# Second attention layer: VectorE adds the mask, the maximum becomes the exponential's bias, and the norms' steps take other slots

## What was changed

In the second layer the four mask matmuls of a unit are gone. VectorE copies the scores out of PSUM while it adds the mask, takes the maximum from the copy in SBUF, and makes a bias for each head from it. ScalarE takes one exponential per head with that bias. In all layers the pieces of the projections take other slots, and one operation on VectorE goes behind its score unit. The steps of both norms take other slots, the post norm ahead of the pre norm, with a tile of its own for each sum, and the end of the pre norm goes from ScalarE to GpSimd. New weights are loaded in several slots rather than in one.

```diff
--- before.py
+++ after.py
...
@@ -405,7 +404,7 @@
         def load_at(layer, kind, m):
             return FIRST + NEXT * (layer - 1) + 2 * ORDER.index(kind) + m
 
-        LOAD_AT = {-2: {5: [("v", 0), ("v", 1), ("k", 0), ("k", 1), ("q", 0)]}, -1: {2: [("q", 1)], 7: [("o", 0), ("o", 1)]}, 0: {}}
+        LOAD_AT = {-2: {1: [("v", 0)], 2: [("v", 1)], 3: [("k", 0)], 4: [("k", 1)], 6: [("q", 0)]}, -1: {2: [("q", 1)], 6: [("o", 0)], 7: [("o", 1)]}, 0: {}}
         HIGH_AT = {-2: {9: [("v", 0)], 10: [("v", 1)]}, -1: {3: [("k", 0)], 4: [("k", 1), ("q", 0)], 5: [("q", 1)]}, 0: {6: [("o", 0)], 7: [("o", 1)]}}
         LOW_AT = {-2: {0: [("v", 0), ("v", 1)]}, -1: {0: [("k", 0), ("k", 1), ("q", 0), ("q", 1)]}, 0: {0: [("o", 0), ("o", 1)]}}
 
...
@@ -473,7 +473,7 @@
 
         def pieces_of(i):
             fills = fills_of(i)
-            spans = [2, 1, 1, 2, 2] + ([2, 2, 2, 2, 2, 1, 1] if len(fills) == 10 else [1, 1, 1, 1, 2, 1, 1])
+            spans = [2,2,1,1,2,2,2,2,2,2,1,1] if len(fills) == 10 else [2,2,1,1,1,2,2,1,1,1,1,1]
             pieces, at = [], 0
             for n in spans:
                 pieces.append([(fills[m // 2], m % 2) for m in range(at, at + n)])
@@ -531,7 +531,7 @@
             before = [] if isinstance(i, int) and i == 0 else ["ot1"]
             if lay(i) == 0:
                 return before + ["coh", "vsum0", "ot0", "vsum1"]
-            return before + (["pre"] if pre(i) else []) + (["post"] if post(i) else []) + ["ot0"]
+            return before + (["post"] if post(i) else []) + (["pre"] if pre(i) else []) + ["ot0"]
 
         def b_turn(i, name):
 
@@ -547,7 +547,7 @@
 
             if not isinstance(n, int):
                 return n - 17 + 1 if kind == 0 else n - 16
-            turns = [(m, i) for i in range(ALL) for m, yes in ((1, pre(i)), (0, post(i))) if yes]
+            turns = [(m, i) for i in range(ALL) for m, yes in ((0, post(i)), (1, pre(i))) if yes]
             return turns.index((0, n + 1) if kind == 0 else (1, n - 2))
 
         def landing(n):
@@ -704,20 +704,16 @@
                 c, b = divmod(u, NB)
                 m = c // 2
                 n = UNITS * i + u
-                masked = lay(i) == 1
                 if positive(n):
                     pe.wait_ge(shift_done, n)
                 if u % 4 == 0:
                     pe.wait_ge(a_free[0], a_done(i, ("k", m)))
                     pe.wait_ge(a_free[1], a_done(i, ("q", m)))
-                if masked:
-                    for h in range(4):
-                        nc.tensor.matmul(bank_s[:, h, :], k["ident_b"][:], k["mask"][:], start=True, stop=False)
                 at = slice(b * P, (b + 1) * P)
                 for step, (q_t, k_t) in enumerate(((qh, kh), (qh, kl), (ql, kh))):
                     for h in range(4):
                         rows = slice(HD * h, HD * (h + 1))
-                        mm = nc.tensor.matmul(bank_s[:, h, :], q_t[rows, c, at], k_t[rows, c, at], start=step == 0 and not masked, stop=step == 2)
+                        mm = nc.tensor.matmul(bank_s[:, h, :], q_t[rows, c, at], k_t[rows, c, at], start=step == 0, stop=step == 2)
                 mm.then_inc(s_full, 1)
 
             def weigh_values(i, u):
@@ -771,7 +767,7 @@
 
                 pe.wait_ge(b_free, b_turn(i, ("post", "pre")[kind]))
                 pe.wait_ge(sum_step, 2 * (norm_turn(kind, n) + 1))
-                nc.tensor.matmul(bank_b[:, 0:T], k["ones"][:], quarter, start=True, stop=True).then_inc(b_full, 1)
+                nc.tensor.matmul(bank_b[:, 0:T], k["ones"][:], quarter[kind], start=True, stop=True).then_inc(b_full, 1)
 
             for pieces in pieces_of(-1):
                 for fill, part in pieces:
@@ -792,10 +788,10 @@
                         coherence(i, s - 3)
                     if s == 6 and lay(i) == 0:
                         sum_values(i, 0)
-                    if s == 5 and pre(i):
-                        norm_sum(i, 1, i + 2)
                     if s == 8 and post(i):
                         norm_sum(i, 0, i - 1)
+                    if s == (9 if post(i) else 8) and pre(i):
+                        norm_sum(i, 1, i + 2)
                     if s == 10:
                         turn_output(i, 0)
                     at_last = s == 0 and isinstance(i, int) and i % G == 0
@@ -881,6 +877,12 @@
 
             def exponentials(i, u):
                 n = UNITS * i + u
+                if lay(i) == 1:
+                    act.wait_ge(bias_ready, UNITS * local(i) + u + 1)
+                    for h in range(4):
+                        last = nc.scalar.activation(shifted[:, u % 2, h], shifted[:, u % 2, h], ACT.Exp, bias=exp_bias[:, u % 2, h:h + 1], scale=SCALE)
+                    last.then_inc(exp_done, 1)
+                    return
                 act.wait_ge(shift_done, n + 1)
                 nc.scalar.activation(shifted[:, u % 2], shifted[:, u % 2], ACT.Exp, bias=k["lift"][:, 0:1], scale=SCALE).then_inc(exp_done, 1)
 
@@ -914,17 +916,6 @@
             def second_values(p, b):
                 act.wait_ge(v_rest, NB * p + b + 1)
                 nc.scalar.activation(v2[:, b, :, 0:HD], vr[:, b].rearrange("p (h d) -> p h d", h=H), ACT.Copy).then_inc(v_second, 1)
-
-            def norm_end(n, m):
-
-                if m == 0:
-                    act.wait_ge(norm_step[1], 2 * local(n) + 2)
-                for c in (2 * m, 2 * m + 1):
-                    for b in range(NB):
-                        part = xf[:, c, b * P:(b + 1) * P]
-                        last = nc.scalar.activation(part, part, ACT.Identity, bias=bt[1][:, c, b:b + 1], scale=gt[1][:, c, b:b + 1])
-                if m == 1:
-                    last.then_inc(x_normed, 1)
 
             def high_x(n):
                 if lay(n) == 2:
...
@@ -969,6 +957,9 @@
                         high_x(i + 1)
                     if s < UNITS:
                         exponentials(i, s)
+                    if s == 0:
+                        for b in range(NB):
+                            first_values(i, b)
                     if s == 1:
                         for b in range(NB):
                             second_values(i, b)
@@ -979,15 +970,13 @@
                         nc.scalar.activation(ce[:], cz[:], ACT.Exp, scale=-1.0).then_inc(coh_e, 1)
                     if s < UNITS:
                         high_probs(i, s)
-                    if s == 2 and pre(i):
+                    if s == (6 if post(i) else 4) and pre(i):
                         act.wait_ge(x_loaded, 16 * (i + 3))
                         squares(norm_turn(1, i + 2), landing(i + 2))
-                    if s == 5 and pre(i):
-                        deviation(i, 1, i + 2)
                     if s == 8 and post(i):
                         deviation(i, 0, i - 1)
-                    if s in (9, 10) and pre(i):
-                        norm_end(i + 2, s - 9)
+                    if s == (9 if post(i) else 8) and pre(i):
+                        deviation(i, 1, i + 2)
                     new_weights(i, s)
 
             iterate(act, body)
@@ -1037,7 +1026,22 @@
                     last = nc.vector.tensor_tensor(low[:, 2 * m:2 * m + 2, :], src, f32(high[:, 2 * m:2 * m + 2, :]), ALU.subtract)
                 last.then_inc(a_free[bk], 1)
 
+            def mask_scores(i, u):
+
+                n = UNITS * i + u
+                turn = UNITS * local(i) + u + 1
+                dve.wait_ge(s_full, n + 1)
+                dve.wait_ge(p_low, n - 1)
+                nc.vector.tensor_tensor(shifted[:, u % 2], bank_s, bcast_mid(k["mask"][:], 4), ALU.add).then_inc(shift_done, 1)
+                dve.wait_ge(shift_done, n + 1)
+                nc.vector.reduce_max(top[:, u % 2, :], shifted[:, u % 2], AX_X).then_inc(top_ready, 1)
+                dve.wait_ge(top_ready, n + 1)
+                nc.vector.tensor_scalar(exp_bias[:, u % 2, :], top[:, u % 2, :], -SCALE, LIFT, ALU.mult, ALU.add).then_inc(bias_ready, 1)
+
             def shift_scores(i, u):
+                if lay(i) == 1:
+                    mask_scores(i, u)
+                    return
                 n = UNITS * i + u
                 dve.wait_ge(s_full, n + 1)
                 nc.vector.reduce_max(top[:, u % 2, :], bank_s, AX_X).then_inc(top_ready, 1)
@@ -1086,11 +1090,11 @@
                 part = slice(2 * m, 2 * m + 2)
                 nc.vector.tensor_tensor(otl[:, part, :], bank_b[:].rearrange("p (c t) -> p c t", c=2), f32(oth[:, part, :]), ALU.subtract).then_inc(b_free, 1)
 
-            def add_squares(turn):
+            def add_squares(kind, turn):
                 dve.wait_ge(sq_ready, turn + 1)
                 nc.vector.tensor_tensor(half, sq[:, 0:2, :], sq[:, 2:4, :], ALU.add).then_inc(sum_step, 1)
                 dve.wait_ge(sum_step, 2 * turn + 1)
-                nc.vector.tensor_tensor(quarter, half[:, 0, :], half[:, 1, :], ALU.add).then_inc(sum_step, 1)
+                nc.vector.tensor_tensor(quarter[kind], half[:, 0, :], half[:, 1, :], ALU.add).then_inc(sum_step, 1)
 
```

(48 more changed lines are left out.)

## What the kernel has to compute

```python
# x: 32 x 128 x 512, every layer is added to x; 16 heads of 32
x = x + layer0(x, cond)         # attention with a coherence factor per head
x = x + layer1(x, mask, cond)   # below
x = x + layer2(x, cond)         # conditioned RMS norm, attention, then a gated MLP
x = x + layer3(x)               # a 4 x 4 mix of the four quarters

def layer1(x, mask, conditioning):
    q, k, v = (proj(W) for W in (Wq, Wk, Wv))
    scores = einsum('bhsd,bhtd->bhst', q, k) * D ** -0.5
    scores = where(mask, -inf, scores)
    out = einsum('bhst,bhtd->bhsd', softmax(scores), v) @ Wo.T
    xn = out / sqrt(mean(out * out, -1) + EPS) * rms_scale
    shift, sc = split(silu(conditioning) @ Wc.T + bc, 2)
    return xn * (1 + sc) + shift
```

## The kernel as it stood

| | |
|---|---|
| time, median of 3 runs | 3196.3 us (3194.74 to 3200.7) |
| the profiled execution | 3195.16 us, span 3193.4 us |
| TensorE matmuls busy | 2956.8 us, 93% of the span |
| VectorE busy | 2091.1 us, 65% |
| ScalarE busy | 1453.6 us, 46% |
| GpSimd busy | 627.4 us, 20% |

### Profiler output for the unedited kernel

How to read it: one execution, slowest core, us unless ns; L and a number is a source line. 1 busy time by engine, 2 the same in 40 slices (tenths; PEclk the granted TensorE clock), 3 DMA queues, 4 the chain that set the end, 5 groups by cost and what they waited for, 6 DMA issues and landing times. The chain is left out here.

```text
span 3193.4 us, 69625 instructions
## 1 busy us (share of the span) xinstructions
PE 2956.8 (93%) x27253; PEld 2558.4 (80%) x27253; DVE 2091.1 (65%) x3640; ACT 1453.6 (46%) x2364; POOL 627.4 (20%) x434
## 2 busy tenths in 40 slices
PE   6999999998899999987999999769999999999998
PEld 5899999987888888866878778758888888888886
DVE  5777777767677777778777777564445444556544
ACT  3455544544555555566666666342222233222221
POOL 1222222222111111132111112122222221111111
PEclk7999999999999999989999999879999999999999
DMA  3333333344333333444333333331121132111111
GB/s 137 81 90 84 83 78 89 88 121 104 86 92 89 86 89 89 98 120 87 95 92 99 101 93 86 87 132 65 55 88 57 53 119 67 53 40 40 52 40 40
DMA packets 493849, 266.89 MB, mean 84 GB/s; under 512 B 410752, under 2 KB 468224, under 8 KB 493216
## 3 DMA queue, kind: packets, MB, share of 16 engines
q1 hardware_dynamic: 493728, 265.21, 30.8%
HBM read 122.53 MB, written 41.94 MB: 52 GB/s over the span
## 5 line engine op out<-in xcount | busy, mean ns | idle before, releaser
L885 ACT ACTIVATE att_shifted<-att_shifted,keep_lift 128x512 f32<-128x512 f32 x384 | 276.6, 720 | 320.5 <-DVE att_shifted L1047 319.9
L1043 DVE TENSOR_REDUCE att_top<-att_bank_s 128x4 f32<-128x512 f32 x384 | 262.2, 683 | 193.8 <-PE att_bank_s L720 193.4
L1624 DVE TENSOR_TENSOR mlp_act_t<-mlp_bank_u,mlp_sg 128x512 f32<-128x512 f32 x128 | 88.4, 691 | 454.2 <-ACT mlp_sg L1526 450.5
L1526 ACT ACTIVATE mlp_sg<-mlp_bank_g 128x512 f32<-128x512 f32 x128 | 76.6, 598 | 630.0 <-PE mlp_bank_u L1439 629.8
L1666 POOL TENSOR_TENSOR mlp_al<-mlp_act_t,mlp_ah 128x512 fp32r<-128x512 f32 x128 | 174.8, 1366 | 856.5 <-ACT mlp_ah L1532 856.5
L1051 DVE TENSOR_TENSOR att_pq<-att_shifted,att_pq 128x512 f16<-128x512 f32 x384 | 299.8, 781 | 6.9 <-ACT att_pq L880 6.9
L735 PE MATMUL att_bank_o<-keep_v,att_pt 128*128 128x34 bf16 x7680 | 258.8, 179 | 46.8 <-DVE att_of L1073 35.0
L735 PEld LDWEIGHTS att_bank_o<-keep_v,att_pt 128*128 128x128 f16 x7680 | 224.6, 97 | 91.0 <-issue 41.9
L880 ACT ACTIVATE att_pq<-att_shifted 128x512 f16<-128x512 f32 x384 | 241.2, 628 | 93.4 <-DMA att_pt<-att_pq 83.8
L1047 DVE TENSOR_TENSOR att_shifted<-att_bank_s,att_top 128x512 f32<-128x512 f32 x384 | 265.4, 691 | 16.4
L1229 POOL TENSOR_TENSOR att_vr<-att_vf,keep_v 128x512 f32<-128x512 f32 x96 | 106.6, 1131 | 767.7 <-ACT keep_v L912 767.7
(11 more groups left out here) (257 smaller groups left out, 8232.5 us busy)
## 6 DMA issues: line engine op xcount, KB each, us to landing
resid<-att_xres SPq DMA_DIRECT2D x47, 512.0 KB, 3.0
mlp_xf<-resid SPq DMA_DIRECT2D x32, 512.0 KB, 4.7
mlp_res<-resid SPq DMA_DIRECT2D x32, 512.0 KB, 4.5
att_xin<-resid SPq DMA_DIRECT2D x31, 512.0 KB, 3.8
att_xres<-resid SPq DMA_DIRECT2D x31, 512.0 KB, 4.1
att_xin<-in_x SPq DMA_DIRECT2D x16, 512.0 KB, 4.0
att_xres<-in_x SPq DMA_DIRECT2D x16, 512.0 KB, 3.7
mlp_yt<-resid SPq DMA_DIRECT2D x16, 512.0 KB, 7.0
```

Source lines behind the costliest of these rows:

```text
L885: nc.scalar.activation(shifted[:, u % 2], shifted[:, u % 2], ACT.Exp, bias=k["lift"][:, 0:1], scale=SCALE).then_inc(exp_done, 1)
L1043: nc.vector.reduce_max(top[:, u % 2, :], bank_s, AX_X).then_inc(top_ready, 1)
```

## A guess before measuring

TensorE was taken to set the pace, not alone, with three engines near 32 us a second-layer group. Gains of 80 us (second layer), 20 us (third) and some 10 us (change of layer) gave 3086 us, range 3030 to 3160.

## On the chip

Run time went down by 4.0%.

The changed kernel takes 3067.5 us (3066.4 to 3072.5 in four runs) against 3195.5 us of the kernel before beside it: ratio 0.9601, 95% interval 0.9584 to 0.9618, so 128 us less.

What follows compares the result with a forecast made beforehand.

Steps and rivals of the forecast that it cites:

- this wait, 2.65 us a group: Second layer: TensorE's wait for the norm's added squares, 2.65 us a group, should mostly go with squares a slot earlier.
- The mask matmuls: Second layer: 32 mask matmuls a group leave TensorE's path, claimed to free 3.2 us a group.
- the 0.2 that the prediction put: Second layer: VectorE's one more tiny instruction per unit, put at 0.2 us, some 1.6 us a group.
- one pass now frees the score bank, the wait goes: Second layer: TensorE's wait for the score bank, 6.7 us in eleven groups, goes because one pass frees it, not two.
- The four exponentials: Second layer, ScalarE: four exponentials at 1.64 us replace one of 0.72 us, adding 7.3 us a group.
- the forecast danger, a chain stretched by ScalarE: Four exponentials stretch every unit's chain: 117 us lost against 45 us other gains, about 3268 us; chance of slower 0.08.
- forecast 20 us: Third layer: moved norm steps return about 1.5 us a group of TensorE's idle time, 20 us in all.
- forecast unmoved: First layer: TensorE hardly idles there, so its time stays as it was.
- 80 were forecast: Second layer: 5 us of the 6.5 us a group kept over 16 groups, 80 us.
- The 10 us put on the change of layer: At the change of layer: some 10 us gained.

## Review

### Why the kernel became faster, and where the prediction was off

**The main cause is the order of the steps, not the mask.** The order is that of the pieces of the projections, of the norms' steps, of the start of a group and of the weight loads. With the mask part undone, so that TensorE adds the mask as before and one exponential follows the subtraction, the kernel takes 3059.7 us against 3196.5 before; with the mask part alone in the old order it takes 3230.8 us. So the part that gives the change its name costs 34 us by itself, 19 of them in the second layer and 14 in the third, where it does not act; why the third layer moved stays open. On top of the new order the mask part gains nothing: 3059.7 without it, 3067.5 with it, and the intervals of the two ratios (0.9556 to 0.9588 and 0.9584 to 0.9618) overlap at their ends.

**Second layer: the squares' sum one slot earlier.** VectorE adds the squares of the norm behind the layer, and TensorE waits for that sum. The prediction took this wait, 2.65 us a group, off TensorE's path, and that was right (a group is 256 tokens of a layer, handled in 12 slots). With the squares put back by one slot alone in the new order, the kernel takes 3112.2 us instead of 3059.7, and a group of the second layer 39.8 us instead of 36.1. The wait returns with 29.3 us in eleven groups. The group loses 3.7 us, more than the wait. Its groups are of two kinds, 38.8 to 38.9 and 40.2 to 40.3 us long, and each has the wait of 2.65 us; two neighbours:

```profile
...
core 0: us, PE busy (x) PEld busy (x) DVE busy (x) ACT busy (x) POOL busy (x), PEclk, DMA share, GB/s
1002.90:1043.10 40.20, 37.52 (x468) 33.19 (x468) 31.21 (x58) 22.44 (x36) 6.64 (x5) 0.96 0.40 91
1043.10:1082.00 38.90, 36.22 (x469) 32.37 (x468) 31.18 (x58) 22.53 (x37) 6.62 (x5) 1.00 0.42 94
...
```

The short group loses the wait alone (36.1 and 2.65 us make 38.8). In the long one the granted clock falls to half, 1.2 GHz, for a stretch behind the wait, and TensorE is busy 1.3 us longer with the same matmuls. The old wait can be read from the timeline of the kernel before, VectorE and then TensorE in slot 7 and the start of slot 8:

```profile
...
start us, us, engine line op out<-in xcount [idle before <-releaser]
...
992.77 0.69 DVE L1043 TENSOR_REDUCE att_top<-att_bank_s 128x4 f32<-128x512 f32 x1 [0.80 <-PE att_bank_s L720]
...
997.00 0.42 DVE L1093 TENSOR_TENSOR att_quarter<-att_half 128x256 f32<-128x256 f32 x1
```

```profile
...
994.55 0.28 PE L673 MATMUL att_bank_a<-att_xl,att_wqh 128*128 128x256 f32 x1
997.48 0.81 PE L774 MATMUL att_bank_b<-att_quarter,keep_ones 128*128 128x256 f32 x2 [2.65 <-DVE att_quarter L1093]
...
```

VectorE begins the slot's score unit, the scores of four heads, at 992.77 and ends the squares' sum 4.65 us later, behind everything else of that slot; TensorE has done its own slot at 994.83 and stands 2.65 us.

**The mask matmuls were sized too large, and VectorE could not use the room.** The prediction took 3.2 us a group off TensorE, from the busy time of the 32 matmuls. In the new order with mask matmuls a group of the second layer takes 36.11 us and one of the third, which has none, 34.45, with TensorE at 79 to 80 of 80 us in both; the difference of 1.7 us is an estimate of what they take. The starts give nearly the same: from the last matmul ahead of a unit's scores to the first score matmul it is 0.45 us with the mask matmuls (the median in the second layer of that kernel) and 0.21 us without them (in the changed kernel), so 0.24 us a unit and 1.9 us a group. The busy time was larger because it holds the end of the last matmul, under which the score matmuls already start (four mask matmuls are busy 0.40 us in the timeline, and the next matmul starts 0.32 us after the first). From the formula in the Trainium skill, "TensorE: Matmul & The Clock Gate", section "Single matmul latency", the estimate for 128 columns at the full clock is 219 ns; the rows of the kernel before show a mean of 223 ns, which agrees and says that this mean is a latency and no spacing.

Even this did not come back. The bias is the one instruction that VectorE gained in each unit. It takes 0.33 us and not the 0.2 that the prediction put, 2.6 us a group: VectorE's share rises from 65.3 of 80 us without the mask part to 71.0 with it. TensorE then waits 15.6 us in 12 groups for the score bank and 5.1 us for the normalised output, both from VectorE, and drops from 79.97 to 75.95 of 80 us. The group is 36.5 us long, not shorter. So the step "one pass now frees the score bank, the wait goes" failed too: it grew from 6.7 to 15.6 us.

**The four exponentials were sized too large, and did no harm in the second layer.** The prediction put 1.64 us for four; they are busy 4 times 0.32, 1.28 us. VectorE waits for the probabilities' high part from ScalarE for only 2.4 us in 440, so the forecast danger, a chain stretched by ScalarE, did not set the time of the changed kernel. Whether one exponential in their place would gain anything was not tried.

**Third layer: forecast 20 us, measured 64.** This term was off by a factor of three, and the move that it named was not needed for most of it. The prediction thought that 1.5 us of TensorE's idle 3.9 us a group would return, from moving the steps of the norm ahead of this layer. TensorE's waits in the third layer of the kernel before, 1560 to 1960 us:

```profile
...
engine line waited for: us in total, times, longest us
PE att_bank_s L720 <- DVE att_shifted L1047: 18.6, 30, 0.9
PE att_bank_o L735 <- DVE att_of L1073: 18.4, 10, 1.8
PE att_bank_s L720 <- DVE att_ql L1037: 2.4, 10, 0.3
```

Nearly all of the idle time returned (0.3 us a group is left, at 79.35 of 80 us), and the clock with it (0.98 to 1.00 in the rows): 39.0 to 34.4 us. The norm's move adds little to that. With all its steps back on their old slots and engine, in the new order without the mask part, the group takes 35.2 us. With its slots alone put back in the changed kernel the group takes 35.1 us and the whole kernel 3067.1 us, no more than the 3067.5 with the move, as the three groups around the change of layer then take 135.3 us and not 144.8.

What did it instead is the other parts together. In the kernel before, the new slots for the pieces of the projections give 37.6 us by themselves. The new start of the group (ScalarE's first exponential ahead of the copies of the values, VectorE's low part of the output behind the score unit) gives 39.8 by itself, slower than 39.0. With the new start, the new pieces give 35.2 us (the norm as before), and the moved norm gives 35.9 (the pieces as before). So with the start either brings most of the gain. Either they take work of VectorE out of the eight slots in which it handles scores or they give it more of TensorE's time there, and once TensorE no longer waits, the rest has little to give; this reading is argued from the order of the steps, while the lengths are measured. Which step of the group's start helps stays open. So does a rival: in the three kernels whose third layer takes 39 us a group or more (the kernel before, and those with the mask part alone and the start alone) a small copy on VectorE takes 2.35 us in 15 of its 16 groups, as the last section shows; in the kernel with the new pieces alone it takes 0.16 us in all 16. No run took this copy away and left the rest in its old place, so its share of the gain is not known.

**First layer: forecast unmoved, 9 us less.** Its groups take 42.5 us for 42.8 (42.6 with the new pieces alone, 43.1 with the new start alone, 43.4 with the old pieces in the new order). More than half of the 9 us lies in its last group but one, 48.7 us before and 43.3 after; it takes 49 to 50 us in the three other kernels that load the new weights as before, and 43 to 44 in all that load them in several slots. That the loads are the cause was not tried by itself.

**The total** of 3086 us was near the 3067.5 measured by luck in part, because errors went both ways: the second layer gave 58 us where 80 were forecast, the third 64 for 20, the first 9 for none. The 10 us put on the change of layer are inside these figures; the three groups around each change became 6 us shorter in all.

### What to carry to other kernels

Where in-order engines hand work to each other slot by slot, look first at which slot a small step stands in: in the new order, a sum of 1.1 us on VectorE one slot earlier was worth 52 us here, while moving 1.7 to 1.9 us of work a group off the busiest engine was worth nothing, as other work came to the engine that this one waits for. Size what leaves TensorE by the distance between starts, or by two stretches with and without it, not by busy time or mean duration. Changes that relieve the same engine do not add: measure each with the others in place and alone. And look at the stages that an edit does not touch: adding the mask on VectorE in the second layer alone moved the groups of the third by 1 us.

### What the runs showed of the hardware

A small copy on VectorE can stand until GpSimd's instruction ends. In the kernel before, third layer, VectorE's copy of the gains and GpSimd's low part of x, from the timelines:

```profile
...
1655.94 2.35 DVE L1100 COPY att_gt<-keep_g 128x8 f32 x1
1658.20 0.16 DVE L1101 COPY att_bt<-keep_b 128x8 f32 x1
...
```

```profile
...
1655.72 2.54 POOL L1222 TENSOR_TENSOR att_xl<-att_xf,att_xh 128x1024 fp32r<-128x1024 f32 x1 [3.64 <-ACT att_xh L936]
```

The copy of 128x8 elements takes 2.35 us and ends within 33 ns of GpSimd's instruction in all 15 cases in which GpSimd was at work when it began; in the other 17 it takes 0.16 us in the mean. In the kernel after it stands in another slot:

```profile
...
1608.70 0.17 DVE L1104 COPY att_gt<-keep_g 128x8 f32 x1
...
```

The changed kernel's bias instruction has the same: 170 ns with GpSimd idle (83 cases), 674 ns in the mean with GpSimd at work (45 cases), and then it too ends within 30 ns of GpSimd's. So its mean is 0.35 us over all 128, 0.33 in the rows of the second layer; with GpSimd idle it stays under the 0.2 us that the prediction put. The Trainium skill, "SBUF — State Buffer", section "Who interferes with whom", says that VectorE's copy and tensor_scalar in a two-port mode share a port pair with GpSimd and that the later of the two blocks until the other is done; the trace agrees with the numbers above. What the collision costs in time here stays open: the kernel that was to show it, with the norm's steps on their old slots and the copies in a later one, was compared with one in which the copies no longer met GpSimd either.

The new start of the group, harmless by its durations, made the kernel before slower by 0.57% (0.4 to 0.74): the groups of the first layer went from 42.8 to 43.1 us and those of the third from 39.0 to 39.8, where TensorE's wait for the low part of q rose from 2.4 to 8.4 us, as the rows of its third layer show:

```profile
...
engine line waited for: us in total, times, longest us
PE att_bank_s L720 <- DVE att_shifted L1047: 18.5, 30, 0.9
PE att_bank_o L735 <- DVE att_of L1073: 18.4, 10, 1.8
PE att_bank_s L720 <- DVE att_ql L1037: 8.4, 10, 0.9
```

What set this wait stays open; with the mask part alone, where nothing of the third layer's work was changed, its groups rose about as much, to 40.0 us.
